# First attention: where the outputs are added, when the indices are turned, and when the context and the router weights are loaded

## The edit

In the first attention VectorE adds two output tiles to the residual ahead of the unit's values, and not behind the unit (units 5 and 7); TensorE turns the next batch's indices, and ScalarE copies them, behind the second pick of unit 3 and not ahead of it; the reload of the context also waits until the last gathered rows were used. The weights of both routers are loaded during the norm in front of them.

```diff
+def router_loads(w, experts, capacity):
+    loads = [("w_router", [P, DK, experts], F32, chunked(w["router"])), ("first_rank", [P, experts], F32, w["first"].partition_broadcast(P))]
+    return loads + ([("lower", [P, P], F32, w["lower"])] if capacity else [])
...
 # router_stage
-            @block.sync
-            def _(sp):
-                for to, of in loads:
-                    sp.dma_start(to[:], of).then_inc(weights, 16)
...
 # deformable_stage, SyncE
                 sp.wait_ge(picked, B * sum(pen))
+                sp.wait_ge(got_used, B * HP)
                 sp.dma_start(C.ctxT[:], C.dram["ctx_T"].rearrange("(k p) t -> p k t", p=P)).then_inc(C.ctx_loaded, 16)
...
 # deformable_stage, TensorE (ScalarE's take_index is moved in the same way)
-                        if hp == 3 and not is_last(b):
-                            pe.wait_ge(lo_taken, (b + 1) * (QUADS * 2) + 2)
-                            turn_index(b + 1)
...
                         pick(b, hp, 1)
...
+                        if hp == 3 and not is_last(b):
+                            pe.wait_ge(lo_taken, (b + 1) * (QUADS * 2) + 2)
+                            turn_index(b + 1)
                         pick(b, hp, 2)
...
 # deformable_stage, VectorE
-                def unit(now, ahead):
+                def unit(now, ahead, outputs=()):
                     make_hot(ahead, 0)
...
                     make_hot(ahead, 2)
+                    for out in outputs:
+                        add_out(*out)
                     if now is not None:
                         values(*now)
                     make_hot(ahead, 3)
...
-                        unit(before(b, u, hp), following(b, u, hp))
+                        tiles = {5: (0, 1), 7: (2, 3)}.get(hp, ()) if not is_first(b) else ()
+                        unit(before(b, u, hp), following(b, u, hp), [(b - 1, t) for t in tiles])
...
-                        if hp == 5 and not is_first(b):
-                            add_out(b - 1, 0)
-                            add_out(b - 1, 1)
-                        if hp == 7 and not is_first(b):
-                            add_out(b - 1, 2)
-                            add_out(b - 1, 3)
...
 # ffn0 (ffn3 likewise, with "lower")
+                early = C.load_early(held, router_loads(dict(router=d["L0_router"], first=d["first0"]), E0, None))
                 norm_stage(nc, C, rows=rows)
-                router_stage(nc, C, dict(router=d["L0_router"], first=d["first0"]), E0, share0)
+                router_stage(nc, C, early, E0, share0)
```

More of the change, by code:

```diff
@@ L881, in channel_mix_stage, with router_stage @@
     C.end_stage()
-def router_stage(nc, C, w, experts, share, capacity=None, add=None):
+def router_loads(w, experts, capacity):
+    loads = [("w_router", [P, DK, experts], F32, chunked(w["router"])), ("first_rank", [P, experts], F32, w["first"].partition_broadcast(P))]
+    return loads + ([("lower", [P, P], F32, w["lower"])] if capacity else [])
+def router_stage(nc, C, early, experts, share, capacity=None, add=None):
     E, N = experts, TILES * experts
@@ L894, in router_stage @@
         sb, psum = stage_tensors(nc, ctx, C.n)
-        wr = sb("w_router", [P, DK, E])
-        first = sb("first_rank", [P, E])
+        tensors, weights = early
+        wr, first = tensors["w_router"], tensors["first_rank"]
         logitsT = sb("logits_T", [P, 2, S])
@@ L909, in router_stage @@
             before, zeros = sb("before", [P, E, TILES]), sb("zeros", [P, TILES])
-            lower = sb("lower", [P, P])
+            lower = tensors["lower"]
         ps_l, ps_t, ps_c, ps_e = psum("ps_logits", 2), psum("ps_turned", 2), psum("ps_counts", 1), psum("ps_equal", 2)
-        weights, logitsT_ready, logitsT_copied = C.sem("weights"), C.sem("logitsT_ready"), C.sem("logitsT_copied")
+        logitsT_ready, logitsT_copied = C.sem("logitsT_ready"), C.sem("logitsT_copied")
         turned, taken, less_max, exp_ready = C.sem("turned"), C.sem("taken"), C.sem("less_max"), C.sem("exp_ready")
         counts_ready, counted, zeroed = C.sem("counts_ready"), C.sem("counted"), C.sem("zeroed")
-        loads = [(wr, w["router"].rearrange("(c p) e -> p c e", p=P)), (first, w["first"].partition_broadcast(P))]
-        if capacity:
-            loads.append((lower, w["lower"]))
         def each(row):
@@ L949, in _ @@
             def _(pe):
-                pe.wait_ge(weights, 16 * len(loads))
+                pe.wait_ge(weights, 16 * len(tensors))
                 with pe.Fori(0, B // 2) as pair:
@@ L976, in _ @@
             def _(dve):
-                dve.wait_ge(weights, 16 * len(loads))
+                dve.wait_ge(weights, 16 * len(tensors))
                 with dve.Fori(0, B // 2) as pair:
@@ L1645, in batch @@
                             take_qo(b + 1, 1 - u, 1)
-                        if hp == 3 and not is_last(b):
-                            take_index(b + 1)
                         if hp == 5 and not is_first(b):
@@ L1654, in batch @@
                             take_qo(b + 1, 1 - u, 3)
+                        if hp == 3 and not is_last(b):
+                            take_index(b + 1)
                         evacuate(b, hp, 2)
@@ L3041, in ffn0 @@
         def ffn0():
-            with nc.sbuf_tensor("normed_rows0", [P, TILES, D], F32) as rows:
+            with nc.sbuf_tensor("normed_rows0", [P, TILES, D], F32) as rows, ExitStack() as held:
+                early = C.load_early(held, router_loads(dict(router=d["L0_router"], first=d["first0"]), E0, None))
                 norm_stage(nc, C, rows=rows)
-                router_stage(nc, C, dict(router=d["L0_router"], first=d["first0"]), E0, share0)
+                router_stage(nc, C, early, E0, share0)
                 sparse_experts_stage(nc, C, d["L0_experts"], E0, share0, ACT.Gelu, 2, SLOTS0, 1, d["lower"], rows, d["L0_b2"])
@@ L3064, in ffn3 @@
                 stacked_attention_stage(nc, C, early, cross=False, causal=True, rope=True, res=y)
-            with nc.sbuf_tensor("normed_rows3", [P, TILES, D], F32) as rows:
+            with nc.sbuf_tensor("normed_rows3", [P, TILES, D], F32) as rows, ExitStack() as held:
+                early = C.load_early(held, router_loads(dict(router=d["L3_router"], first=d["first3"], lower=d["lower"]), E3, CAP))
                 norm_stage(nc, C, gain=d["L3_g2"], layer=False, src=y, rows=rows)
-                router_stage(nc, C, dict(router=d["L3_router"], first=d["first3"], lower=d["lower"]), E3, share3,
-                             capacity=CAP, add=y)
+                router_stage(nc, C, early, E3, share3, capacity=CAP, add=y)
                 sparse_experts_stage(nc, C, d["L3_experts"], E3, share3, ACT.Relu, 3, E3, 2, d["lower"], rows, out=d["out"])
```

## The program it belongs to

```python
def _L0_xattn_ref(k, v, q, mask, Wk, bk, Wv, bv, Wq, bq, Woff, boff, Wo, bo):
...
    K = jnp.einsum('bmd,ed->bme', k, Wk) + bk
    V = jnp.einsum('bmd,ed->bme', v, Wv) + bv
    Qp = jnp.einsum('bqd,ed->bqe', q, Wq) + bq
    off = jnp.einsum('bqd,ed->bqe', Qp, Woff) + boff
...
    loc_x = jnp.mod(ref + off + loc, sign_lens[:, None, None, None])
...
    x0 = jnp.floor(ix)
    dx = ix - x0
...
    sk = 0.5 * (w0 * _gather_pad0(Kh, i0) + w1 * _gather_pad0(Kh, i1))
    sv = 0.5 * (w0 * _gather_pad0(Vh, i0) + w1 * _gather_pad0(Vh, i1))
    scores = jnp.einsum('bhqd,bhqkd->bhqk', Qh / math.sqrt(HD), sk)
    attn = jax.nn.softmax(scores, axis=-1)
    ctx = jnp.einsum('bhqk,bhqkd->bhqd', attn, sv)
...
    return jnp.einsum('bqd,ed->bqe', ctx, Wo) + bo

x = x + _L0_xattn_ref(ctx_1024, ctx_1024, _layernorm(x, axis=-1), ...)
x = x + _L0_ffn_ref(_layernorm(x, axis=-1), ...)     # 14 experts, the best one per row
...
x = x + _moe(_rmsnorm(x, g2), w_router, w1, w2)      # last layer: 8 experts, the best two, 320 places each
```

## Where the time went without the edit

| | |
|---|---|
| time, median of 3 runs (lowest, highest) | 6180.14 us (6169.9, 6185.45) |
| profiled execution: own time, span | 6178.89 us, 6177.1 us |
| busy share of the span: TensorE, VectorE, ScalarE, GpSimd | 79%, 59%, 35%, 32% |
| stretch 640 to 780 us (in the loop of the first attention): busy TensorE, VectorE, ScalarE, GpSimd | 117.57, 108.56, 33.13, 90.07 us of 140 |
| mean granted TensorE clock in that stretch | 0.91 |
| last additions of the first attention, first router's first matmul | 1357 us, 1388 us |

### One profiled run, no edit

One profiled execution on the slowest core, in us unless ns is written; L12 is line 12 of the kernel. 1 busy time (PEld: TensorE's weight loads), 2 busy tenths in 40 slices (PEclk: granted clock), 3 DMA queues, 4 the chain that ended last, 5 costly groups with the idle time before them and its releaser, 6 DMA issues. The chain is left out here.

```text
span 6177.1 us, 85869 instructions
## 1 busy us (share of the span) xinstructions
PE 4875.7 (79%) x26588; PEld 2475.3 (40%) x26588; DVE 3651.1 (59%) x7125; ACT 2148.2 (35%) x3809; POOL 1948.9 (32%) x1730
## 2 busy tenths in 40 slices
PE   6888888864958998469999999985699968888323
PEld 4555555532743333234444444433233334444212
DVE  4877777771026665756666666665566655555612
ACT  3222222211324655233333333331365543444000
POOL 2666666652231110003334333430211101110044
PEclk7999999976978999779999999998799989999666
DMA  3433333322633221000000000000222212221026
GB/s 101 125 85 87 86 86 86 83 67 83 200 116 75 65 64 41 14 27 1 1 0 0 0 0 0 0 6 0 59 70 62 66 43 58 62 65 38 1 97 134
DMA packets 267796, 348.11 MB, mean 56 GB/s; under 512 B 109288, under 2 KB 192362, under 8 KB 262444
## 3 DMA queue, kind: packets, MB, share of 16 engines
q1 hardware_dynamic: 226860, 250.92, 15.1%
q0 software_dynamic: 40704, 94.24, 5.6%
HBM read 252.99 MB, written 90.70 MB: 56 GB/s over the span
## 5 line engine op out<-in xcount | busy, mean ns | idle before, releaser
L2697 DVE TENSOR_REDUCE neg_max<-ps_scores 128x1 f32<-128x512 f32 (+3 forms) x1536 | 917.1, 621 | 576.4 <-PE ps_scores L2341 316.3
L2567 ACT ACTIVATE exps<-ps_scores_T 128x512 f32<-128x512 f32 (+3 forms) x1536 | 798.0, 543 | 867.6 <-PE ps_scores_T L2356 506.5
L1556 POOL DMA_INDIRECT gathered<-kv_table,row_index x768 | 795.1, 1035 | 502.0 <-issue 233.3
L2341 PE MATMUL ps_scores<-k_stack,q_stack 96*128 96x512 bf16 (+4 forms) x1536 | 571.4, 373 | 117.4 <-DVE neg_max L2697 89.0
L1751 PE MATMUL ps_picked<-ctx_T,kv_parts 128*64 128x512 bf16 x5376 | 613.2, 383 | 11.1 <-DVE ctx_T L1949 6.0
L731 DVE TENSOR_TENSOR exps<-ps_scores_T,max_spread 128x1024 f32<-128x1024 f32 x256 | 313.3, 1224 | 505.9 <-PE ps_scores_T L511 440.3
L2356 PE MATMUL ps_scores_T<-q_stack,k_stack 98*128 98x512 bf16 (+4 forms) x1536 | 555.0, 363 | 52.3 <-DMA q_stack<-max_parts 24.7
L1949 DVE TENSOR_SCALAR ctx_T<-index_all,key_numbers 128x1024 bf16<-128x1024 f16 x896 | 382.5, 489 | 198.4 <-PE ps_picked L1751 152.7
L651 ACT ACTIVATE exps<-exps 128x1024 f32<-128x1024 f32 x256 | 270.5, 1057 | 448.2 <-DVE exps L731 448.2
L1751 PEld LDWEIGHTS ps_picked<-ctx_T,kv_parts 128*64 128x64 bf16 x5376 | 293.9, 111 | 309.8 <-issue 43.8
L438 POOL TENSOR_TENSOR total<-total,exps 128x1024 f32<-128x1024 f32 x128 | 300.8, 2350 | 297.0 <-ACT exps L651 297.0
(11 more groups left out here) (451 smaller groups left out, 8098.6 us busy)
## 6 DMA issues: line engine op xcount, KB each, us to landing
index_all<-index_rows SPq DMA_DIRECT2D x224, 256.0 KB, 3.2
q_parts_dram<-q_parts SPq DMA_DIRECT2D x144, 128.0 KB
k_parts_dram<-k_parts SPq DMA_DIRECT2D x144, 128.0 KB
q_stack<-q_parts_dram SPq DMA_DIRECT2D x96, 192.0 KB
k_stack<-k_parts_dram SPq DMA_DIRECT2D x96, 192.0 KB
kv_table<-kv_rows SPq DMA_DIRECT2D x128, 128.0 KB
gathered<-kv_table,row_index POOLq DMA_INDIRECT x768
q_stack<-q_parts_dram SPq DMA_DIRECT2D x96, 128.0 KB
```

Of the source, the lines that this page charges most:

```text
L1556: nc.gpsimd.indirect_dma_start(got[x][:, t, n - pen[hp], h, :], None, table[u][hp // 2], bass.IndirectOffsetOnAxis(ap=row_idx[u][:, t, hp, ...
L2341: ins = nc.tensor.matmul(ps_s[u % 2][:, :keys(t)], stack["q"][c][:MAX_ROW, hh, t * P:(t + 1) * P], stack["k"][c][:MAX_ROW, hh, :keys(t)], ...
L2567: nc.scalar.activation(exps[i % 2][:, h, q0:], ps_t[u % 2][:, q0:], ACT.Exp).then_inc(exp_done, 1)
L2697: nc.vector.tensor_reduce(neg_max[ahead[1] % 2][:, u:u + 1], ps_s[u % 2][:, :keys(t)], AX_X, ALU.max, negate=True).then_inc(maxed, 1)
```

## Expected

The prediction took the first attention's loop, where TensorE and VectorE take turns, as the main place of gain: 72 + 6 + 7 = 85 us, taken as 78 us, giving 6102 us, range 6076 to 6138.

## Timing with the edit

The edit saved 1.6% of the run time.

The changed kernel takes 6071.01 us (median of 4 runs, 6061.16 to 6094.81) against 6175.02 us of the kernel before (median of 4, 6165.33 to 6185.45). The ratio is 0.9839, with a 95% interval of 0.9823 to 0.9855: 99 us less (0.0161 x 6175), 90 to 109 us by the interval. The ratio is estimated from all runs and isn't the quotient of the two medians, which lie 104 us apart. The range of the prediction began at 6076 us.

What follows compares the result with a forecast made beforehand.

Steps and rivals of the forecast that it cites:

- its sign: Whole kernel: faster by over 0.3% with chance 0.92, within 0.3% 0.06, slower 0.02.
- The main cause: First attention's loop: TensorE's table rebuild waits until VectorE has added the previous batch's outputs, 76.5 us in 12 waits.
- The size of a pass: First attention's loop: additions in front of the values take 6 us off per pass, 12 x 6 = 72 us.
- the deduction for gains that return: Whole kernel: some of the 85 us likely returns as waits of VectorE elsewhere or for gathers, so 78 us.
- The way to a loss: First attention: moved additions wait for output matmuls, VectorE stalls as long as TensorE did; time about 6,190 us.
- the routers: Both routers: weights loaded in the norm save about 3.4 us each, 7 us in two.
- The reload: End of first attention: reloading the context later returns about 6 us of a 7.08 us wait, hidden under the norm.
- The index turn: First attention's loop: nothing seen in the later index transposes, no gain counted.

## Looking back

### Why the prediction was right in its cause and its sign, and too careful in its size

**The main cause, right.** Twice per batch TensorE had to rebuild a quarter of the key and value table in PSUM banks that VectorE had not yet read, because the addition stood behind the unit's values in VectorE's program, though the outputs had long been there. That was the forecast's mechanism, and it is what the runs show. With the additions alone put in front of the values the kernel took 82 us less (ratio 0.9867, 0.985 to 0.9883) of the full change's 99 us (0.9839, 0.9823 to 0.9855), and TensorE's waits for them fell from 76.5 to 22.0 us. With everything but that, it took 17 us less and the waits were 77.1 us.

**The size of a pass, nearly right.** The forecast took 6 us off each of 12 passes (one such rebuild each), 72 us. With the additions alone, five batches of the loop took (157.3 - 143.9) x 5 = 67 us less and the stretch from the last batch to the end of the stage 10.8 us less: 78 us, 6.5 us a pass. TensorE's shorter wait is 54.5 us of that. Another part is its clock: the first bank's 512 small matmuls of the rebuild took 102.4 us before and 87.0 us with the additions alone, and in one pass the same 16 matmuls took 3.68 us behind a wait of 5.03 us, and 2.05 us behind one of 2.24 us; the clock granted to them was 0.53 and 1.00 (1.00 is 2.4 GHz, 0.50 is 1.2 GHz). In that pass the forecast let TensorE start 4.66 us sooner and yet took off 6, with no row for the difference; measured were 4.8 us by the earlier start and 1.6 us by the clock, 6.26 us for the whole pass, so that this term came close partly by luck. The granted clock of a batch of the loop, in windows of 157.33 us before and 146.41 and 143.47 us after:

```profile
610.25:767.58 157.33, 133.53 (x1000) 81.09 (x1000) 124.21 (x277) 38.70 (x80) 97.68 (x97) 0.92 0.32 85
```

```profile
575.94:722.35 146.41, 133.54 (x1000) 79.78 (x1000) 124.56 (x277) 38.80 (x80) 99.00 (x98) 0.93 0.33 91
722.35:865.82 143.47, 129.60 (x1000) 76.32 (x1000) 124.34 (x277) 38.88 (x80) 97.92 (x96) 0.96 0.34 93
```

The columns are the window, its length, busy us of TensorE, weight loads, VectorE, ScalarE and GpSimd, the granted clock (0.92, then 0.93 and 0.96), the DMA share and GB/s. The Trainium skill, "TensorE: Matmul & The Clock Gate", Part 1, says that the array's clock falls to its lower level when the engine has been idle and comes back when it is busy; the trace agrees, 3.68 us at 0.53 against 2.05 us at 1.00 for the same 16 matmuls.

**What was wrong: the deduction for gains that return.** The sum was 85 us, and 7 us were taken off because "some is likely to return as waits of VectorE elsewhere or for the gathers". Nothing returned. In the batches just shown VectorE stood still for 33.1 us of 157.3 before, and for 21.9 of 146.4 and 19.1 of 143.5 after, about as much less as the batch got shorter. VectorE's waits for the picks fell from 107.3 to 30.3 us, and GpSimd's waits for VectorE to use up gathered rows from 166.9 to 89.4 us. The additions only changed places on an engine that had been waiting behind the very rebuild it held up, so the stall went on both sides at once. The way to a loss that the forecast named, additions that wait for the output matmuls in their new place, didn't occur: VectorE waited for `ps_a` 7.1 us before and 7.1 us after, both times behind the loop.

**What was mis-sized: the routers.** The forecast was 3.4 us for each, the time between the request for the weights and the first matmul. The last router's path got 168.9 - 161.6 = 7.3 us shorter, and so it did with the router loads moved alone (161.7). About 3.8 us of it is the wait (36.5 us from the norm's start to the first matmul, 32.7 after). The rest is again the clock: behind a wait of 5.99 us the first two groups of four matmuls took 3.58 and 3.21 us, the first at a granted clock of 0.50, and behind one of 2.17 us they took 1.88 us each, the first at 1.00. The first router gained 2.8 us in the changed kernel, where its first two groups still took 2.73 and 3.49 us behind a wait of 3.01 us, and 5.2 us with the router loads moved alone, where only the first was slow (3.41 us). So the two gave 10 to 13 us and not 7; with them alone the kernel took 15 us less (0.9976, 0.9966 to 0.9986).

**The reload, less than forecast.** About 6 us were forecast, nearly the whole wait of 7.08 us for the last gathered rows. That wait is 7.08 us before, 7.63 us with the additions alone and 5.82 us with the router loads moved alone, and 2.36 to 2.71 us in the three kernels that reload later: 3 to 5 us. That it stays hidden was right: no trace shows a wait for the reloaded context. The reload wasn't run by itself; it is what those three kernels share and the others lack.

**The index turn, right.** Nothing was expected; with the index turn put back a batch took 143.9 us against 144.5, and the ratio was 0.9845 (0.9827 to 0.9864), not told apart from the full change.

**The account.** 78 us of the additions, 3 to 5 of the reload, 10 to 13 of the routers: 91 to 96 us, inside the measured 90 to 109. The forecast took 78 us, 21 us too little: 7 were given away without a row that showed where they would go, 3 to 6 are the routers, whose clock behind the shortened wait wasn't counted, 6 are the additions, and the reload gave 1 to 3 less than its 6. The other 10 of the 31 us between the forecast of 6102 us and the measured 6071 us are no step of the forecast: it started from 6180.14 us, the kernel before then measured 6175.02, and the medians lie 5 us further apart than the ratio says. With 99 us taken off 6180.14 the time would have been 6081 us, above the lower end of 6076. What stays open is the last 3 to 8 us: the untouched stages of one and the same program text vary by more (4560.9 to 4583.8 us over six profiled executions).

### What to carry to other kernels

When one engine waits for a small instruction of another, look where that instruction stands in the other's program; if its inputs were ready long before, moving it ahead of work that nobody waits for shortens the waits on both sides. Take nothing off such a sum for "gains that return" unless a row names the next wait. A TensorE wait that is cut short can also be worth more than its length: look at how long the first matmuls behind it take, and at the clock granted to them.

### What the runs showed of the hardware that was not expected

The same four matmuls took 1.88 us at a granted clock of 1.00 or about 3.6 us at 0.50: in the last router 3.58 us behind 5.99 us of waiting, 1.88 us behind 2.17 us. The length of the wait alone doesn't decide it: in the first router they took 2.73 us behind 3.01 us in the changed kernel, 1.88 us behind 2.85 us with all but the additions, and 3.41 us behind 2.39 us with the router loads moved alone. What decides there isn't shown.

Stages whose code is identical take different times in different executions, and the granted clock differs with them: the second layer's attention took 664.6 us at 0.92 and 653.8 us at 0.94, with 427 us of VectorE work in both. Over all untouched stages the spread was 23 us in six executions. The Trainium skill, "TensorE: Matmul & The Clock Gate", Part 1, calls the number of slow matmuls at the start of a kernel run-variable; the traces show the like within a long one, 579.3 and 566.9 us of TensorE for the same 2848 matmuls of that attention. A difference of that size between two traces is therefore no evidence on a change; the part of it that lies in the touched stages is.
